# A four-layer sandwich kernel written anew: centred unscaled x, block-diagonal keys, full-height bias, a ring of 16 pairs, and one order of steps for each engine

## What was changed

x is kept centred. ACT subtracts the mean (`centre`), PE transposes the centred x without its scale, and the factor 1/std is used later: inside the exponential of the routing, the activation of SiLU, the Taylor step, the bias step, or not at all where another LayerNorm follows, whose epsilon is then scaled instead. Only the first LayerNorm still scales x ahead of the transposes, on ACT. The keys are stored with two heads on the diagonal and zeros beside them, so that one matmul of 128 rows serves two heads; the units of attention are cut by pairs of heads. The query weights are split in two halves of 256 columns. The biases are added by matmuls over all 128 rows, from a tile of two parts for each bias. `orders` (the differences of the log-factorials) moves from DVE to POOL. The ring holds 16 pairs, the low parts are made by half pairs, the first three pairs are also loaded and rounded by halves, and all low parts are made on POOL. Twenty matmuls of zeros stand ahead of and between the first products. The last step is stored by halves. The common list is replaced by a list for each engine.

```diff
-RAW, RING = 4, 13
+RAW, RING = 4, 16
+HALVED = (0, 1, 2)
 def unit(u):
-    return (0, u, 0, QPK) if u < NKV else (1, (u - NKV) // 2, 2 * (u % 2), 2)
+    return (0, u // 2, 2 * (u % 2), 2) if u < NKV else (1, (u - NKV) // 4, (u - NKV) % 4, 1)
...
-ORDER = """
-stats.0 norm.0 lntr.0 xhi.0 stats.1 norm.1 lntr.1 xlo.0 kv.0 kv.0.1 kv.0.2 w.0 w.1 xhi.1 bias.0 w.2 bias.0.1
...
+SP_ORDER = """
+x.0 cf.0 brow.0 w.0.1 id.0 w.0.2 w.1.1 x.1 w.1.2 w.2.1 mask.0 w.2.2 w.4.0 w.3.0 w.5.0 w.6.0 w.8.0 w.10.0 w.7.0 w.9.0
...
+ACT_ORDER = """
+bias.0 centre.0.0 whi.0.1 const.0 norm.0 whi.0.2 xhi.0.0 whi.1.1 const.1 whi.1.2 centre.1.0 evac.0 norm.1 whi.2.2
+const.2 khi.0 whi.2.1 xhi.1.0 whi.4.0 qhi.0.0 whi.3.0 kkeep.0 qkeep.0.0 qkeep.0.1 whi.5.0 qhi.0.1 evac.1 exp.0 exp.1
...
+DVE_ORDER = """
+fill.8 stats.0 xlo.0.0 stats.1 ropek.0 klo.0 rope.0.0 xlo.1.0 qlo.0.0 rope.0.1 max.0 qlo.0.1 max.1 ropek.1 max.2
+rope.1.0 klo.1 plo.0 max.3 plo.1 max.4 rope.1.1 qlo.1.0 max.5 plo.2 max.6 plo.3 qlo.1.1 plo.4 max.7 ctx.0.0 ctx.0.1
...
+POOL_ORDER = """
+fill.3 fill.7 fill.0 fill.6 fill.2 fill.4 fill.1 rsf.0.0 bias.0 wlo.0.1 wlo.0.2 wlo.1.1 rsf.1.0 wlo.1.2 wlo.2.1
+wlo.2.2 wlo.4.1 fill.5 wlo.5.2 wlo.3.2 orders.0 wlo.3.1 vparts.0 wlo.5.1 vparts.1 wlo.6.1 wlo.4.2 wlo.6.2 wlo.7.2
...
+PE_ORDER = """
+warm.0 warm.1 warm.2 warm.3 warm.4 warm.5 warm.6 warm.7 warm.8 warm.9 warm.10 warm.11 warm.12 warm.13 warm.14 warm.15
+warm.16 lntr.0.0 kv.0.0 warm.17 kv.0.1 warm.18 kv.0.2 q.0.0 q.0.1 lntr.1.0 q.0.2 q.0.3 q.0.4 warm.19 ktr.0 kv.1.0
+qtr.0.0 q.0.5 qtr.0.1 kv.1.1 scores.0 kv.1.2 scores.1 q.1.0 q.1.1 q.1.2 scores.2 q.1.3 qtr.0.2 probt.0 qtr.0.3
...
+            def orders():
+                pool.wait_ge(s_cf, 16)
+                pool.tensor_tensor(cfac[:, 0:NORD], cf[:, C_DISC:C_DISC + NORD], cf[:, C_DISC + 1:C_DISC + 1 + NORD],
+                                   ALU.subtract).then_inc(cfac_diff, 1)
...
+            def norm(t):
+                act.wait_ge(frstd_done[t], 1)
+                act.wait_ge(xc_ready[t], 1)
+                act.activation(xn[t][:, :], X[t][:, :], ACT.Copy, scale=rsf[t][:, :]).then_inc(xn_ready[t], 1)
+            def centre(t, n):
+                if n == 0:
+                    act.wait_ge(nmean[t], 1)
+                    if ("norm", t, 0) in DVE_STEPS:
+                        act.wait_ge(xn_ready[t], 1)
+                    ins = act.activation(X[t][:, :], X[t][:, :], ACT.Identity, bias=m0[t][:, 3:4])
+                    ins.then_inc(xc_ready[t], 1)
+                    return
+                act.wait_ge(xs_ready[t], n)
+                act.activation(X[t][:, :], xn[t][:, :], ACT.Identity, bias=shift[t][:, :]).then_inc(xc_ready[t], 1)
...
             def kkeep(t):
                 act.wait_ge(ktr_done[t], 1)
+                act.wait_ge(*FILL[(1, 0)])
+                act.wait_ge(*FILL[(2, 0)])
+                for ab in range(2):
+                    rows = slice(64 * ab, 64 * ab + 64)
+                    ins = act.activation(KTt[rows, :, ab, t * P:(t + 1) * P],
+                                         KTb[t][rows, :].rearrange("p (n k) -> p n k", n=NPAIR), ACT.Copy)
+                ins.then_inc(kkept[t], 1)
...
-            def norm(t, n):
-                dve.wait_ge(frstd_done[t], n + 1)
-                dve.tensor_scalar(xn[t][:, :], X[t][:, :], mvf[t][:, 0:1], rsf[t][:, :], ALU.subtract,
...
-            def fix(t, n):
-                dve.tensor_scalar(X[t][:, :], X[t][:, :], shift[t][:, :], None, ALU.subtract)
...
             def back(t, n):
                 dve.wait_ge(brstd_done[t], n + 1)
-                dve.tensor_tensor(shift[t][:, :], mvb[t][:, 0:1], rsb[t][:, :], ALU.mult)
-                ch.link(dve.scalar_tensor_tensor(out=X[t][:, :], in0=Ob[t][:, :], scalar=rsb[t][:, :], in1=X[t][:, :],
-                                                 op0=ALU.mult, op1=ALU.add))
+                if n == 3:
+                    dve.tensor_scalar(shift[t][:, :], mvb[t][:, 3:4], rsb[t][:, :], m0[t][:, 0:1], ALU.mult, ALU.add)
+                else:
+                    dve.tensor_scalar(shift[t][:, :], mvb[t][:, 0:1], rsb[t][:, :], -1.0, ALU.mult, ALU.mult)
+                dve.wait_ge(xc_ready[t], n + 1)
+                for c in ((slice(0, 256), slice(256, H)) if n == 3 else (slice(0, H),)):
+                    dve.scalar_tensor_tensor(out=xn[t][:, c], in0=Ob[t][:, c], scalar=rsb[t][:, :], in1=X[t][:, c],
+                                             op0=ALU.mult, op1=ALU.add).then_inc(xs_ready[t], 1)
+            def fin(t, h):
+                c = slice(256 * h, 256 * h + 256)
+                dve.wait_ge(xs_ready[t], 4 + h)
+                dve.tensor_scalar(xn[t][:, c], xn[t][:, c], shift[t][:, :], None, ALU.add).then_inc(x_ready[t][h], 1)
+            def fstat(t, n):
+                dve.wait_ge(xc_ready[t], n + 1)
+                mean_var(X[t][:, :], t, mvf)
+                dve.tensor_scalar(mvf[t][:, 2:3], mvf[t][:, 1:2], EPS, None, ALU.add).then_inc(fvar_done[t], 1)
                 if n < 3:
-                    mean_var(X[t][:, :], t, mvf, fvar_done)
-                else:
-                    dve.tensor_scalar(X[t][:, :], X[t][:, :], shift[t][:, :], None,
-                                      ALU.subtract).then_inc(x_ready[t], 1)
+                    dve.tensor_scalar(mvf[t][:, 3:4], mvf[t][:, 1:2], EPS, EPS, ALU.add, ALU.mult)
...
+            def warm(n):
+                if n == 0:
+                    pe.wait_ge(*FILL[(8, 0)])
+                pe.matmul(PTb[1][:, :], zeros[:, 0:P], zeros[:, :], start=True, stop=True, skip_group_check=True)
             def lntr(t, n):
-                pe.wait_ge(xn_ready[t], n + 1)
-                transposes(pe, Tb[t], [xn[t][:, k * P:(k + 1) * P] for k in range(KT)]).then_inc(lntr_done[t], 1)
+                if n == 0:
+                    pe.wait_ge(ident_done, 1)
+                    pe.wait_ge(xn_ready[t], 1)
+                else:
+                    pe.wait_ge(xc_ready[t], n + 1)
+                x = xn[t] if n == 0 else X[t]
+                transposes(pe, Tb[t], [x[:, k * P:(k + 1) * P] for k in range(KT)]).then_inc(lntr_done[t], 1)
...
+            def bias(bank, which, done, t):
+                pe.wait_ge(bsel_done, 1)
+                pe.wait_ge(bias_done, 1)
+                pe.matmul(bank, bsel[which], brow[:, 0:bank.shape[1]], start=False, stop=True,
                           skip_group_check=True).then_inc(done[t], 1)
...
+            def narrow(bank, t, name, i, s, passes, done):
+                a, b = passes[s]
+                for k in range(KT):
+                    if k % 2 == 0 and b:
+                        wait_lo(pe, i, k // 2)
+                    elif k % 2 == 0 and s == 0:
+                        wait_hi(pe, i, k // 2)
+                    w = ring[:, i % RING, b, k * 256:(k + 1) * 256]
+                    ins = pe.matmul(bank, xT[t][:, a, k * P:(k + 1) * P], w, start=s == 0 and k == 0,
+                                    stop=s == 2 and k == KT - 1, skip_group_check=True)
+                if s == 2 and done:
+                    ins.then_inc(done[t], 1)
+                return ins
...
+            def q(t, n):
+                h, s = n // 3, n % 3
+                pe.wait_ge(xlo_done[t], 1)
+                narrow(Qb[t][h][:, 0:QW // 2], t, "q", PAIR["q"] + h, s, X_FIRST, None)
+                if s == 2:
+                    qbias(t, h)
...
             def scores(u):
-                t, g, j0, nj = unit(u)
-                at = slice(64 * (g % 2), 64 * (g % 2) + 64)
+                t, p, j0, nj = unit(u)
-                v = Sb[u % 2][:, :].rearrange("p (j k) -> p j k", j=nj)
-                pe.matmul(v[:, :, t * P:(t + 1) * P], identb, mask.unsqueeze(1).broadcast_to([P, nj, P]), start=True,
-                          stop=False, skip_group_check=True)
+                v = Sb[u % 2][:, :].rearrange("p (j k) -> p j k", j=2 * nj)
+                pe.matmul(v[:, :, t * P:(t + 1) * P], mi[:, 0, :], mi[:, 1, :].unsqueeze(1).broadcast_to([P, 2 * nj, P]),
+                          start=True, stop=False, skip_group_check=True)
                 for j in range(nj):
-                    ins = pe.matmul(v[:, j, :], QT[t][at, g // 2, (j0 + j) * P:(j0 + j + 1) * P],
-                                    KTt[at, g // 2, 0:(t + 1) * P], start=False, stop=j == nj - 1,
-                                    skip_group_check=True)
+                    ins = pe.matmul(v[:, 2 * j:2 * j + 2, :], QT[t][:, p, (j0 + j) * P:(j0 + j + 1) * P],
+                                    KTt[:, p, :, 0:(t + 1) * P], start=False, stop=j == nj - 1, skip_group_check=True)
                 ins.then_inc(scores_done, 1)
...
```

More of the change, by code:

```diff
@@ L194, in build @@
-        sb(top, "early_rest", [P, 1648], mybir.dt.uint8)
-        with ExitStack() as first:
[L197 to L204, removed]
+        with ExitStack() as middle:
+            pw = tiles(middle, "powers", [P, NORD + 1, P], F32)
+            near = tiles(middle, "near", [P, 2, P], F32)
```

(101 more changed lines are left out.)

898 lines of the change are left out of this document (465 added, 433 removed).

## The computation

```python
x = x + LN(attn(LN(x)))      # 32 query heads, 8 KV heads, head size 16, RoPE, causal softmax, biases
x = x + LN(moe(LN(x)))       # base @ W.T + LoRA of rank 8 from the top 2 of 28 experts, chosen by logits
x = x + LN(taylor(LN(x)) + silu(LN(x) @ G.T) * (LN(x) @ U.T) @ D.T)   # inner size 1248
#   taylor: delta = h @ gate.T - point; sum over m = 1..6 of (delta**m / m! * (h @ up.T)) @ fuse[m].T,
#   and the orders over 4 only where |delta| <= 2.5
x = x + LN(silu(LN(x) @ W1.T + b1) * (LN(x) @ W2.T + b2) @ W3.T + b3) # inner size 512
```

## Baseline

| measure | value |
|---|---|
| time, median of 3 runs | 233.49 us (233.27 to 233.52) |
| the profiled execution's own time | 232.89 us |
| span of its slowest core | 231.1 us |
| spans of the 8 cores | 218.9 to 231.1 us |
| PE busy | 183.5 us (79%) |
| DVE busy | 143.6 us (62%) |
| POOL busy | 99.4 us (43%) |
| ACT busy | 96.9 us (42%) |

### Profiler output for the unedited kernel

The page is one execution under the profiler, slowest core; times in us unless marked ns, Lnnn a source line. Parts: engine busy times, 40 slices in busy tenths (PEclk is TensorE's granted clock), DMA queues, the critical chain, the costliest instruction groups (busy, mean ns, idle before and its releaser), DMA issues.

```text
span 231.1 us, 2732 instructions; the slowest of 8 cores (218.9 to 231.1 us)
## 1 busy us (share of the span) xinstructions
PE 183.5 (79%) x984; PEld 143.5 (62%) x984; DVE 143.6 (62%) x258; ACT 96.9 (42%) x176; POOL 99.4 (43%) x73
## 2 busy tenths in 40 slices
PE   0188798999994798793494969599999998498990
PEld 0175576778772786572373848388888986376760
DVE  1599984568869878979718375751022069765454
ACT  2284238656968437557104146203654452102110
POOL 3479960000056605463506342924697785410000
PEclk9999587557999589769599599769999999679998
DMA  6944340000023402027500520240455520000002
GB/s 154 301 167 156 103 169 3 0 1 4 0 84 100 136 0 91 3 92 272 180 4 3 182 69 22 92 180 18 167 172 191 184 91 0 0 0 0 3 0 91
DMA packets 6209, 20.13 MB, mean 87 GB/s; under 512 B 690, under 2 KB 1074, under 8 KB 6196
## 3 DMA queue, kind: packets, MB, share of 16 engines
q1 hardware_dynamic: 6196, 19.96, 26.0%
HBM read 19.43 MB, written 0.52 MB: 86 GB/s over the span
## 4 chain that ended last, share of the span: by engine, by line
PE 56%; DVE 31%; issue 3%; ACT 3%; DMA 3%; POOL 2%; SPq 1%; POOLq 0%; DVEq 0%
PE bank L290 25%; PE bank L298 12%; PE bank L834 11%; DVE x_normed L532 5%; PE bank L770 4%; DVE bn_stats L520 4%; DMA x<-x 3%; DVE order_factor L697 3%; DVE back_shift L615 2%; PE bank L767 2%; DVE x L616 2%; PE bank L801 2%; DVE x_normed L598 1%; DVE probs_lo L584 1%; DVE powers L670 1%
## 5 line engine op out<-in xcount | busy, mean ns | idle before, releaser
L363 POOL TENSOR_TENSOR weights_hi_lo<-weights_raw,weights_hi_lo 128x1024 fp32r<-128x1024 f32 (+1 forms) x33 | 77.9, 2376 | 65.1 <-ACT weights_hi_lo L406 65.1
L290 PE MATMUL bank<-weights_hi_lo,xT_hi_lo 128*128 128x512 f32 (+1 forms) x336 | 80.6, 399 | 1.4 <-DVE weights_hi_lo L515 0.7
L290 PEld LDWEIGHTS bank<-weights_hi_lo,xT_hi_lo 128*128 128x128 f32 x336 | 63.5, 224 | 13.9 <-DVE xT_hi_lo L540 2.0
L834 PE MATMUL bank<-weights_hi_lo,hT_hi_lo 128*128 128x512 f32 (+1 forms) x138 | 39.0, 430 | 1.0 <-DVE hT_hi_lo L654 0.9
L406 ACT ACTIVATE weights_hi_lo<-weights_raw 128x1024 fp32r<-128x1024 f32 (+1 forms) x35 | 35.4, 1043 | 6.6 <-PE bank L834 4.0
L834 PEld LDWEIGHTS bank<-weights_hi_lo,hT_hi_lo 128*128 128x128 f32 (+1 forms) x138 | 27.4, 206 | 8.1 <-DVE hT_hi_lo L654 1.8
L298 PE MATMUL bank<-constants_f,x_normed 128*128 128x128 f32 x40 | 10.1, 400 | 26.1 <-DVE x_normed L532 21.8
L298 PEld LDWEIGHTS bank<-constants_f,x_normed 128*128 128x128 f32 x40 | 6.6, 199 | 28.3 <-DVE x_normed L532 16.6
L450 ACT ACTIVATE probs<-bank,minus_max 128x128 f32<-128x128 f32 (+1 forms) x64 | 22.1, 427 | 1.2 <-DVE minus_max L579 1.2
L356 POOL TENSOR_TENSOR back_rstd<-back_mean_var,minus_half 128x1 f32<-128x1 f32 x8 | 4.4, 548 | 40.9 <-DVE back_mean_var L522 40.9
L298 PE MATMUL bank<-constants_f,probs 128*128 128x128 f32 x96 | 18.8, 342 | 3.7 <-DVE probs_lo L584 2.3
(11 more groups left out here) (97 smaller groups left out, 203.4 us busy)
## 6 DMA issues: line engine op xcount, KB each, us to landing
weights_raw<-w SPq DMA_DIRECT2D x34, 512.0 KB, 3.3
x<-x SPq DMA_DIRECT2D x2, 256.0 KB, 4.9
late_rows<-rows SPq DMA_DIRECT2D x1, 512.0 KB, 4.5
out<-x SPq DMA_DIRECT2D x2, 256.0 KB, 2.0
weights_raw<-w SPq DMA_DIRECT2D x1, 256.0 KB, 2.6
constants_f<-cf SPq DMA_DIRECT2D x1, 147.0 KB, 3.6
constants_bf<-cb SPq DMA_DIRECT2D x1, 64.0 KB, 9.5
local_point<-rows SPq DMA_DIRECT2D x1, 64.0 KB, 3.1
```

Source lines behind the costliest of these rows:

```text
L290: ins = pe.matmul(bank, xT[t][:, a, k * P:(k + 1) * P], weight(name, k, b, per_pair), start=first and k == 0 and n == 0, stop=final and k ...
L363: pool.tensor_tensor(ring[:, i % RING, 1, 0:n], raw[:, i % RAW, 0:n], ring[:, i % RING, 0, 0:n].bitcast(F32), ALU.subtract).then_inc(w_lo, 1)
L834: ins = pe.matmul(Ob[t][:, :], hT[t][0:rows_of, a, f * P:(f + 1) * P], weight(name, m, b)[0:rows_of], start=first and n == 0, stop=final a ...
```

## Forecast, written ahead of the run

It saw about 48 us of PE idle, mostly between layers, waiting for the next normalised x. Sum: 233.5 - 17 - 5 - 2 - 3 - 4 + 6 = 208.5 us; it predicted 208 us, between 197 and 221 us.

## On the chip

New time over old: 0.770, so faster.

The new kernel takes 179.19 us, the median of 10 runs (178.17 to 187.13), against 233.29 us for the kernel before. The ratio is 0.770, with a 95% interval of 0.767 to 0.773. That is 54 us less; the prediction had 25 us less, and its range began at 197 us.

The account below looks back on a forecast made before the run.

Parts of the forecast that it names:

- its 17 us: Hand-over of x between layers: ACT centring replaces the chain, about 3.7 us less each, five of seven waits fully exposed.
- VectorE's long instruction at the start: DVE's 6.02 us subtraction of five numbers, on the chain ahead of the RoPE of the keys, to move to POOL.
- The terms for the start: Start of the kernel: moving the subtraction to POOL and starting the products by halves gives back 5 us.
- its clock: Twelve query matmuls, 4.87 us: with PE kept busy from early on they may run at the higher clock, worth 2 us.
- the orders and the last store: Separate orders and the halved last store together save about 4 us.
- The 6 us set against the gain: Queries in two halves: matmuls double from 24 to 48, at up to 0.4 us each, about 6 us more on PE.
- fewer score matmuls: Attention: fewer score matmuls, on twice the rows, save about 3 us.
- the tail: End of the kernel: the halved last store, priced together with the separate orders at 4 us.

Follow-up runs that it names:

- the three parts that were tested: New kernel with the old hand-over, score matmuls on 64 rows and DVE's small operands in SBUF put back together: 218.3 us on average of two runs.

## Afterwards

### Why the prediction had the direction right and the size wrong

The kernel went from 233.3 to 179.2 us, 54.1 us less, where 25 us less had been forecast. The main cause of the outcome is the shorter hand-over of x between layers, 23.0 us: with the old hand-over alone put back, the new kernel took 202.2 us. Behind it come what is left when the three parts that were tested are undone together (about 15 us, a remainder, with the orders, the earlier start and a clock effect in attention in it), DVE's operands in PSUM (11.2 us) and the block-diagonal keys (4.2 us).

The sum was 29 us short, and two of its steps failed. It took the busy time of PE as fixed work: it fell by 29.2 us, mostly by the clock, and the hand-over came out 6 us dearer than its 17 us. And it took VectorE's long instruction at the start as a cost of its own. The terms for the start, its clock, the orders and the last store were 11 us together (5 + 2 + 4), where the operands in PSUM and the remainder gave about 26 us. The operands had no term at all, though the new kernel keeps the results of RoPE, the reciprocals of the softmax sums and the Taylor delta in PSUM, where the kernel before has them in SBUF. The 6 us set against the gain for the queries in two halves didn't show up either.

**The hand-over: the mechanism was right, its price was not.** The prediction read a chain of bn_stats, power and scaling ahead of each tile's transposes, 4.3 us long, saw PE wait 21.8 us for it, and counted 17 us, from five waits at 3.7 us, which is 18.5 us. It took all of the 21.8 us as waits between layers. They are not: 10.8 us in 2 waits stand ahead of the first layer, where the change leaves the scaling in place, and 11.0 us in 5 waits stand between layers. The waits of PE for x_normed in the kernel before, from 0 to 15 us and from 60 to 231 us:

```profile
PE bank L298 <- DVE x_normed L532: 10.8, 2, 7.0
```

```profile
PE bank L298 <- DVE x_normed L532: 11.0, 5, 3.0
```

So the 17 us are more than the waits read for them held. That they come near the idle time of the test is luck: with the old chain put back into the new kernel PE was idle for 14.3 us more, since it had less other work to fill the chain (16.6 us in 6 waits), and the time rose by 23.0 us. The prediction counted idle time alone; the step that failed here is the one that took the busy time of PE as fixed work. After it had stood idle from 123.8 to 126.85 us, PE ran at a granted clock of 0.50, 1.2 GHz. Matmuls that compute nothing, put into the six waits of the kernel with the old hand-over, brought it from 202.2 to 194.5 us: 7.7 us of the 23.0 us are the low clock. The row was at hand in the kernel before:

```profile
99.86:102.70 2.84, 2.84 (x16) 2.75 (x17) 1.29 (x2) 1.88 (x4) 2.13 (x1) 0.50 0.42 162
116.59:119.39 2.80, 2.80 (x14) 1.98 (x12) 0.00 (x0) 0.00 (x0) 0.00 (x0) 1.00 0.03 6
```

These are windows of the kernel before, with PE's busy time and instructions first and the granted clock third from the end. In the first it makes twelve matmuls of 256 columns, in the second twelve of 512 columns, in the same time, at half and at full clock.

Over half of the old chain is one instruction, and most of its time goes with POOL's work beside it. The scaling on DVE, with all eight of its instructions in the kernel before, and POOL beside the one at 124.24 us:

```profile
L532 DVE TENSOR_SCALAR x_normed<-x,front_mean_var,front_rstd x8: 542/2182/2562, 6.3 to 208.2; 128x512 f32<-128x512 f32 x8
```

```profile
124.17 4.84 POOL L363 TENSOR_TENSOR weights_hi_lo<-weights_raw,weights_hi_lo 128x1024 fp32r<-128x1024 f32 x2
```

In four of the six later hand-overs it takes 2.55 to 2.56 us, begun 0.07 us behind a subtraction of weights on POOL, and in the two with POOL idle 0.54 and 0.55 us. So 2.0 us of such a hand-over of 4.4 us go with POOL's subtraction, and the prediction counted them as the scaling's own time. No run moved that subtraction out of the way with the rest as it was.

**The sum had next to nothing for the busy time, and over half of the gain was there.** By its terms (2 us for the clock at the start and 3 us for fewer score matmuls, against 6 us for more query matmuls) PE's busy time rose by 1 us. It fell by 29.2 us, from 183.5 to 154.3 us. The granted clock accounts for most of it: a mean of 0.855 over 231.1 us is 67 us at half clock (2 x 0.145 x 231.1), and 0.988 over 176.0 us is 4 us; 63 us less at half clock are up to 31 us less busy. Two other changes are in the 29.2 us: the matmuls of zeros, without which PE is busy for 149.2 us, 5.1 us less, and the block-diagonal keys, without which it is busy for 163.6 us, 9.3 us more. The Trainium skill, page "TensorE: Matmul & The Clock Gate", section "HAM oscillation — how this bites in real kernels", prices low clock in the same way, as its duration times one half. The traces agree in size, with an estimate of 31 us by that rule against 29.2 us measured, but with the zeros and the keys in the measured number they are no exact test.

**That the idle time fell as forecast is luck.** The terms for the hand-over, the start, the orders and the tail were 26 us, and PE's idle time fell by 25.9 us. But the matmuls of zeros only turn idle time into busy time: without them the kernel took as long (178.9 us) and PE was idle for 28.2 us, 19.4 us less than before and not 25.9 us. The prediction took the tail and the separate orders at 4 us and the start at 5 us. The first product of probabilities with v (its low part) started at 41.6 to 44.0 us on the eight cores before and at 29.5 to 31.7 us after, 11 to 15 us earlier. With the old hand-over, the matmuls on 64 rows and the operands in SBUF put back together it started at 32.2 to 35.1 us on seven cores and at 40.6 us on the slowest. So on the seven 7 to 11 us of the earlier start belong to what that kernel kept, the orders and the loads by halves among it.

**What held DVE up at the start was seen, and not understood.** The prediction took a subtraction of five numbers, 6.02 us, as a cost of that one instruction, to be saved by moving it. DVE and POOL in the kernel before, in the timeline:

```profile
15.23 6.10 DVE L697 TENSOR_TENSOR order_factor<-constants_f 128x5 f32<-128x5 f32 x1
21.25 0.21 DVE L548 TENSOR_TENSOR rope_tmp<-bank,constants_f 128x64 f32<-128x64 f32 x1
...
21.82 1.95 DVE L551 TENSOR_TENSOR qk_roped<-qk_roped,rope_tmp 128x128 f32<-128x128 f32 x1
```

```profile
14.75 1.83 POOL L370 TENSOR_TENSOR bias_qkv<-bias_raw,bias_qkv 33x768 fp32r<-33x768 f32 x1 [1.33 <-ACT bias_qkv L418]
16.54 2.39 POOL L363 TENSOR_TENSOR weights_hi_lo<-weights_raw,weights_hi_lo 128x1024 fp32r<-128x1024 f32 x1
18.90 2.40 POOL L370 TENSOR_TENSOR bias_dense_out<-bias_raw,bias_dense_out 33x1024 fp32r<-33x1024 f32 x1
21.27 2.35 POOL L363 TENSOR_TENSOR weights_hi_lo<-weights_raw,weights_hi_lo 128x1024 fp32r<-128x1024 f32 x1
```

The DVE instruction ends at 21.33 us, where POOL goes from one instruction to the next, and the following one with both inputs in SBUF ends at 23.77 us, just behind the next such change. The ones between them, with an input in a bank (PSUM), take 0.21 to 0.28 us. It is a matter of the operands, not of that instruction: with the small operands back in SBUF and the arithmetic unchanged, the new kernel took 190.4 us, 11.2 us more, and DVE was busy for 14.3 us more, though the subtraction itself, on DVE again, took 0.16 us. The Trainium skill, page "SBUF — State Buffer", section "Who interferes with whom", states that a DVE instruction with two SBUF inputs contends with a POOL instruction that reads SBUF, and one with at most one SBUF input, outside the two-port modes, does not. The traces agree: the Taylor powers, twelve instructions of one shape, took 347 to 349 ns with one input in PSUM, and with both in SBUF seven took 352 to 354 ns and five 1233 to 1290 ns. The 6.10 us are more than one POOL instruction (2.4 us at most): DVE got its turn only at the end of the third. The scaling of x in the hand-over, with one tensor in SBUF as its input, took 2.56 us beside POOL and 0.54 us without it, so one input doesn't always spare an instruction the wait; no run here shows why.

**The queries in two halves cost nothing like 6 us.** The prediction set 0.4 us a matmul against 24 more matmuls and wrote 6 us, where the product is 9.6 us. The price was read from twelve of 512 columns in 4.87 us, a stretch of the kernel before whose granted clock was 0.58:

```profile
26.96:31.80 4.84, 4.84 (x14) 3.55 (x13) 4.74 (x8) 1.82 (x3) 4.70 (x5) 0.58 0.36 118
```

After, eight of 256 columns take 0.95 us, 0.12 us each, against 0.23 us for one of 512 (six in 1.40 us):

```profile
103.25 1.40 PE bank L881 x6
...
107.25 0.95 PE bank L867 x8
```

Half the columns take half the time at full clock, so by these rows the split costs PE no time to speak of; no run put the undivided queries back.

**The smaller terms.** The block-diagonal keys were put at 3 us and measured 4.2 us. The higher clock at the start, by PE kept busy from early on, was put at 2 us. The matmuls of zeros did bring it: without them the first twelve products of 256 columns took 2.93 us, where twelve further on took 1.61 us. But it gained no time: without the zeros the kernel took 178.9 us.

**What stays open.** With the three tested parts undone the kernel took 218.3 us, so about 15 us of the gain are left to the separate orders, the halved loads, the larger ring and the halved store; no run took these apart. Up to half of these 15 us may come about through the clock in attention, in a way that isn't settled: against the one execution of the kernel before that took 225.9 us, only 8 us are left. In the profile of the kernel before, the slowest core ran at half clock through attention (0.50 from 38 to 54 us, though PE was busy all that time; 1.00 on the other seven) and ended last. Over 14 executions the cores fall into two groups: 219.1 to 225.3 us at a mean clock of 0.886 to 0.917, and 228.4 to 232.4 us at 0.851 to 0.868. One execution, of 225.9 us, had no core in the second group; the others took 230.8 to 234.2 us. The new kernel's cores are at 1.00 from 24 to 75 us, all eight. Score matmuls on 64 rows didn't bring the half clock back, and no run found what removed it. Two things bear on it. With matmuls of the identity put into the waits of the kernel before, five cores stood at 0.50 for 17 to 21 us of attention and ended 5 to 8 us behind the other three. And with the three parts undone the slowest core (220.1 us, the others 210.5 to 215.4 us) was at 0.50 for 10 us from 21 us on and for 7 us from 38 us on, so some of the half clock was back there.

### What to carry to other kernels

Price an idle stretch of TensorE together with what follows it: the granted clock by windows tells whether the matmuls behind a wait run at half speed, and a gain in idle time then brings a gain in busy time that no instruction count shows. Matmuls that only keep PE busy are to be taken out of its busy time before idle times are compared. Prices of instructions are to be read at the clock that the new kernel will have. When a small VectorE instruction lasts microseconds, put POOL's timeline beside it and count its SBUF inputs before it is moved (the scaling of x, with one, was slow beside POOL too); an operand in PSUM can be the cheaper cure.

### What the runs showed of the hardware that was not expected

- Matmuls whose results nobody uses made a kernel faster: 47 of them in six waits took 202.2 us to 194.5 us. Placed too generously (86 in the kernel before, 11 us of them on the chain) they gained 1.0 us at most, 232.6 against 233.6 us.
- A DVE instruction on five numbers lasted 6.10 us and outlasted two whole POOL instructions in a row; in the new kernel with the operands in SBUF the same kind, begun 0.12 us before POOL's change of instruction, took 0.16 us. The scaling of x took 2.56 us beside POOL and 0.54 us without it.
- The rows' granted clock is not to be taken as it stands at the start. It is 1.00 in each window of 2 us until 24 us before and until about 170 us in the new kernel without the zeros, yet there the first matmuls of 256 columns follow one another by 0.21 us until about 15 us, and by 0.12 us later. So the mean clocks above count the start as full, and the 67 us at half clock in the kernel before are rather too few.
